# Deformable sampling: value and offset loads issued from ScalarE's queue, exponentials ahead of the hats

**Profile.** The page is one execution under the profiler, slowest core; times in us unless marked ns, Lnnn a source line. Parts: engine busy times, 40 slices in busy tenths (PEclk is TensorE's granted clock), DMA queues, the critical chain, the costliest instruction groups (busy, mean ns, idle before and its releaser), DMA issues. The chain is left out here.

```text
span 7474.2 us, 179904 instructions
## 1 busy us (share of the span) xinstructions
PE 5389.9 (72%) x66770; PEld 4301.0 (58%) x66770; DVE 4610.0 (62%) x9867; ACT 3105.4 (42%) x6093; POOL 2061.0 (28%) x1846
## 2 busy tenths in 40 slices
PE   5773554444545757777779987476888888887999
PEld 3442443333433434444459985355777777776999
DVE  4775776767774755555556652134666666665666
ACT  2333443434432235555532222024666666663222
POOL 2445766666662310101011110001111111111111
PEclk7886777777777989999989998688999999998999
DMA  4223444444443210000011113642000000001111
GB/s 99 80 83 94 139 137 134 138 135 138 139 135 92 88 48 22 24 23 24 21 42 39 44 33 55 121 65 62 15 15 15 15 15 15 15 15 36 40 44 37
DMA packets 415948, 473.27 MB, mean 63 GB/s; under 512 B 233236, under 2 KB 370617, under 8 KB 405067
## 3 DMA queue, kind: packets, MB, share of 16 engines
q1 hardware_dynamic: 415371, 466.06, 23.1%
HBM read 297.07 MB, written 181.69 MB: 64 GB/s over the span
## 5 line engine op out<-in xcount | busy, mean ns | idle before, releaser
L1178 PE MATMUL sa_y_ps<-sa_band,sa_v 64*32 64x112 f32 x25088 | 668.3, 369 | 858.6 <-DMA sa_v<-xp 834.7
L828 POOL TENSOR_TENSOR sa_part<-sa_hat,sa_hatm 112x400 f32<-112x400 f32 x1008 | 1054.4, 1084 | 533.0 <-DVE sa_hatm L990 533.0
L1178 PEld LDWEIGHTS sa_y_ps<-sa_band,sa_v 64*32 64x32 f32 x25088 | 560.0, 127 | 965.7 <-issue 951.2
L1567 ACT ACTIVATE m_hT<-m_hp,m_b 128x448 f32<-128x448 f32 x504 | 320.3, 636 | 748.6 <-PE m_hp L102 538.9
L1001 DVE TENSOR_TENSOR sa_wt_ps<-sa_wt_ps,sa_part 112x400 f32<-112x400 f32 x1008 | 580.4, 576 | 26.2 <-ACT sa_wt_ps L1120 11.1
L100 PE MATMUL m_yp<-m_w_high,m_h_high 128*112 128x256 f32 x1792 | 506.1, 282 | 0.0
L101 PE MATMUL m_yp<-m_w_low,m_h_high 128*112 128x256 f32 x1792 | 502.1, 280 | 0.0
L102 PE MATMUL m_yp<-m_w_high,m_h_low 128*112 128x256 f32 x1792 | 502.0, 280 | 0.0
L100 PE MATMUL sp_g_ps<-sp_x_high,sp_wq_high 128*128 128x260 f32 x1176 | 402.9, 343 | 123.0 <-ACT sp_kB L2955 107.3
L2798 POOL TENSOR_TENSOR sp_rstd<-sp_mv,sp_half 128x1 f32<-128x1 f32 x98 | 54.0, 551 | 1290.3 <-DVE sp_mv L2848 1290.3
L1135 ACT ACTIVATE sa_yT<-sa_y_ps,sa_sides 128x224 f32<-128x224 f32 x112 | 50.1, 447 | 811.0 <-PE sa_y_ps L1178 811.0
(11 more groups left out here) (249 smaller groups left out, 14130.3 us busy)
## 6 DMA issues: line engine op xcount, KB each, us to landing
sa_band<-sheets SPq DMA_DIRECT2D x448, 154.0 KB, 3.0
sheets<-sa_wt SPq DMA_DIRECT2D x224, 171.5 KB
sa_band<-sheets SPq DMA_DIRECT2D x224, 112.0 KB, 2.7
m_xt<-one SPq DMA_DIRECT2D x56, 448.0 KB
two<-m_yo SPq DMA_DIRECT2D x56, 448.0 KB
sa_band<-sheets SPq DMA_DIRECT2D x224, 98.0 KB, 3.0
om<-fr_oms SPq DMA_DIRECT2D x14, 1512.0 KB, 6.9
sa_om<-om SPq DMA_DIRECT2D x112, 189.0 KB, 3.0
```

The costliest lines, as they stand in the source:

```text
L828: pool.tensor_tensor(part[:, two, k].rearrange("p s (t g) -> p s t g", g=GROUPS), gx.to_broadcast(shape), gy.to_broadcast(shape), ALU.mult ...
L1178: ins = pe.matmul(to[:, c], v_sb[rows, (q + dx) % RING, group * GC:(group + 2) * GC], band[rows, q % 2, :, at:at + 2].rearrange("p y g -> ...
L1567: nc.scalar.activation(hT[:, c], hp[:, (k * HC + c) % 4, 0:MT], ACT.Gelu, bias=b1_sb[:, c:c + 1]).then_inc(h_ready, 1)
```

**Timings so far.**

| | before |
|---|---|
| time, median of 3 runs | 7473.86 us (7470.82 to 7488.56) |
| the profiled execution: its own time | 7475.77 us |
| its span | 7474.2 us |
| mean granted TensorE clock | 0.873 |
| busy over the span: PE, DVE, ACT, POOL | 72%, 62%, 42%, 28% |
| PE idle before L1178, ended by the DMA of sa_v | 834.7 us |

**Task.**

```python
B, H, W, C, G = (4, 56, 56, 256, 16); K = 9; GC = C // G
def _dcn(x, ...):
    xp = x @ w_in + b_in
    x1 = depthwise_conv_3x3(x) ; x1 = _gelu(_ln(x1, ln_dw_g, ln_dw_b))
    offset = x1 @ w_off + b_off
    mask = softmax((x1 @ w_mask + b_mask).reshape(B, H, W, G, K), axis=-1)
    y = _dcnv3_core(xp, offset, mask)
    return y @ w_out + b_out
def _dcnv3_core(x, offset, mask):
    # for every pixel, group and tap: px = gx + dx + off_x, py = gy + dy + off_y,
    # the four neighbours of (px, py), bilinear weights, zero outside the image
    for cx, cy in ((x0, y0), (x0 + 1, y0), (x0, y0 + 1), (x0 + 1, y0 + 1)):
        wgt = (1 - jnp.abs(pxf - cx)) * (1 - jnp.abs(pyf - cy))
        v = jnp.take_along_axis(xg, idx, axis=1)
        acc = acc + (wgt * valid)[..., None] * v
    return (acc * mask).sum(over the 9 taps)
x = x + gamma1 * _ln(_dcn(x, ...), ln1_g, ln1_b)
```

**Patch.** SyncE no longer loads values or offsets. ScalarE's own DMA queue does: the offsets of five columns on behind the hats, and, behind the take of column g's product, the values of the column eight on, which go into the slot that this product was the last to read. The loads ahead of the first column of each half become eight instead of six and are ScalarE's too. On ScalarE the exponentials of a column stand in front of its hats instead of behind them. On VectorE a tap's addition (the fifth) moves ahead of the product of hat and mask. The wait for column g's product in front of the value load is for the same count as the take's.

```diff
--- before.py
+++ after.py
@@ -714,12 +714,6 @@
                 wait(sp, centred, g - 3)
                 sp.dma_start(om_sb[:, q % 4], omv[g]).then_inc(om_ready[q % 4], 16)
 
-            def load_v(h, c, slot):
-                for b in range(2):
-                    first = (((c + h * WIDE) * 2 + b) * WIDE) * C
-                    sp.dma_start(v_sb[b * APART:(b + 1) * APART, slot], bass.AP(xp.tensor, first, [[C, PIECE], [PIECE * C, STEP], [1, C]]))\
-                        .then_inc(v_ready[slot], 16)
-
             def spread_out(g, q):
 
                 wait(sp, evicted, g + 1)
@@ -754,23 +748,9 @@
                         dst = ov[(n // CHUNKS) * 2 + b, r0:r0 + y1 - y0, bass.ds(c0, w)]
                         sp.dma_start(dst, src[b * SIDE + y0:b * SIDE + y1]).then_inc(stored[a], 16)
 
-            def enter(h):
-                if h == 0:
-                    for a in range(2):
-                        load_x(0, a)
-                if h:
-                    wait(sp, y_made, SIDE)
-                for c in range(SPAN - 1):
-                    load_v(h, c, c)
-
             def body(n, h):
                 for j in range(COLS):
                     g = n * COLS + j
-                    wait(sp, y_made, g - 1)
-                    load_v(h, (n - h * CHUNKS) * COLS + (j + SPAN - 1), (j + SPAN - 1) % RING)
-                    ahead = near(n, j, 5)
-                    if ahead:
-                        load_om(*ahead)
                     ahead = near(n, j, 1)
                     if ahead:
                         spread_out(*ahead)
@@ -794,10 +774,12 @@
                 sp.dma_start(dst, src).then_inc(w_ready, 16)
             for g in range(5):
                 load_om(g, g)
+            for a in range(2):
+                load_x(0, a)
             sp.wait_ge(emptied, 1)
             spread_out(0, 0)
             fold_back(0, 0)
-            walk(body, enter)(sp)
+            walk(body)(sp)
             for a in range(2):
                 store(NCH - 1, a)
                 sp.wait_ge(stored[a], NCH * 64)
@@ -1066,8 +1048,8 @@
                     tap(2)
                     do(divide, 3)
                     tap(3)
+                    tap(4)
                     do(weigh, 3)
-                    tap(4)
                     do(take, -2)
                     tap(5)
                     do(measure, -2)
@@ -1114,6 +1096,18 @@
                 act.wait_ge(centred, g + 1)
                 act.activation(mask[:, q], mask[:, q], ACT.Exp).then_inc(exped, 1)
 
+            def load_v(h, c, slot):
+                for b in range(2):
+                    first = (((c + h * WIDE) * 2 + b) * WIDE) * C
+                    act.dma_start(v_sb[b * APART:(b + 1) * APART, slot], bass.AP(xp.tensor, first, [[C, PIECE], [PIECE * C, STEP], [1, C]]))\
+                        .then_inc(v_ready[slot], 16)
+
+            def load_om(g, q):
+
+                act.wait_ge(hatted, g - 3)
+                act.wait_ge(centred, g - 3)
+                act.dma_start(om_sb[:, q % 4], omv[g]).then_inc(om_ready[q % 4], 16)
+
             def clear(g):
 
                 wait(act, evicted, g)
@@ -1134,20 +1128,37 @@
                 wait(act, o_made, g - 1)
                 act.activation(turned(q), half_of(q, 0), ACT.Identity, scale=sides[:, 0:1]).then_inc(y_halved, 1)
 
-            def body(n, h):
+            def enter(h):
+
+                wait(act, y_made, h * SIDE)
+                for c in range(RING):
+                    load_v(h, c, c)
+
+            def body(n, h, last=False):
                 for j in range(COLS):
-                    for step, d in ((weigh, 3), (exp, 3), (take, 0), (evict, 2)):
+                    for step, d in ((exp, 3), (weigh, 3), (load_om, 5), (take, 0), (evict, 2)):
                         at = near(n, j, d)
                         if at:
                             step(*at)
+                        if step == take and not (last and j >= 2 * MARGIN):
+
+                            act.wait_ge(y_made, n * COLS + j + 1)
+                            load_v(h, (n - h * CHUNKS) * COLS + (j + RING), j)
 
             clear(0)
+            enter(0)
             for g in range(3):
+                exp(g, g)
                 weigh(g, g)
-                exp(g, g)
             for g in range(2):
                 evict(g, g)
-            walk(body)(act)
+            for h in range(2):
+                if h:
+                    enter(h)
+                body(h * CHUNKS, h)
+                with act.Fori(h * CHUNKS + 1, (h + 1) * CHUNKS - 1) as n:
+                    body(n, h)
+                body((h + 1) * CHUNKS - 1, h, True)
 
         @block.tensor
         def _(pe):
```

**Effect.** The kernel now needs 0.62% less time.

The changed kernel takes 7430.25 us (median of 4 runs, 7424.88 to 7442.63) against 7481.2 us for the kernel before in the same comparison: a ratio of fast runs of 0.9938, 95% interval 0.9924 to 0.9952 (the quotient of the two medians is 0.9932). The forecast was 7340 us with a range of 7275 to 7420 us; the gain is about 50 us, not 134. The traced execution after is the slowest of its four (7442.63 us; the traced one before took 7475.77), so the traces account for a part of the 50 us: the sampling stage ends 37 us earlier in them.

What follows compares the result with a forecast made beforehand. The prediction took two nearly level sampling-stage loops to bound ordinary columns, SyncE and transfers those with stores or residual loads. Gaining 112 x 1.2, about 134 us, with other stages unchanged, gave 7340 us, between 7275 and 7420 us.

Steps and rivals of the forecast that it cites:

- two loops that were nearly level: Sampling stage: one through ScalarE and VectorE, closing every 12.34 us; one spanning two columns, 22.3 us from evict to take.
- The ScalarE and VectorE loop: Sampling stage, evict through hats, exponential, softmax, nine taps to next evict: 12.34 us falls by 1.37 to about 11.0 us.
- An ordinary column falls to about 11.3 us: Sampling-stage column without store or residual load: from 12.34 to about 11.3 us, set by 22.7 us over two columns.
- the values' landing: End of the two-column loop: product started 3.6 us after the last fold issue; band landing 2 to 3, gain about 1.
- the loop over two columns: Evict, spread, eight fold issues, values' issues and landing, product, take: 22.3 us, less 1, plus 1.4, is 22.7 us.
- The price put on the two load issues: On ScalarE between take and evict: two issues, 1.4 us on SyncE, added to the loop over two columns.
- Columns with a store or a residual load gain the same 1 to 1.5 us: Sampling stage, where SyncE and transfers bind: same gain, for issues gone from the queue against those now delaying the evict.
- the sum: Sampling stage: 112 columns x 1.2 us, about 134 us gained; other stages unchanged.
- The rival of the forecast: Sampling stage: band lands late, ScalarE issues add 1.7 us to 42 columns, rest gain 0.35; about 7520 us; slower 0.06.

**Why the prediction was right in its direction and wrong in its size.**

**Main cause.** The change takes one limit off each of two loops that were nearly level, VectorE's wait for the exponential and SyncE's load issues, and it needs both: with the exponentials moved alone the kernel kept its time (ratio 0.9996, 0.9986 to 1.0005), with the loads moved alone it took 28 us more, with both it gained about 50 us (ratio 0.9938). The gain ends so early because two further limits stand right behind. First, in the columns around a store the band's last packets wait for the store's rows, which move one after another for 18 to 21 us (shown in the last section). Second, VectorE's instructions with both inputs in SBUF, the on-chip memory, wait for GpSimd's running instruction. With each store cut to one row, and so most of the output left out, the change gained 37 us (7257.91 to 7220.66 us), and the changed kernel another 73 us (to 7148.16 us) once GpSimd's products were cut to a fifth as well, which leaves out four of five horizontal shifts. With the products cut and the stores left whole the changed kernel stayed within the uncertainty of its time (7424.48 against 7430.25 us). So each of the two limits hides what lies behind the other. The kernel before with cut products and small stores was not run, so how much of the 110 us is the change's own and how much the cut products' stays open.

**"The ScalarE and VectorE loop falls by the 1.37 us wait, to about 11.0 us": wrong.** The forecast took VectorE's 1.37 us of waiting off the column and left every other duration as it was. The wait went, 181.4 to 7.6 us over the stage, but VectorE does not run at 11.0. With the stores' transfers out of the way its column closed in 11.9 us with VectorE busy for 96% of it. The subtraction of the maximum had grown from a mean of 0.51 to 0.88 us and the division from 0.30 to 0.54 us. With GpSimd's products cut to a fifth they took 0.31 and 0.30 us. The slip was to take a VectorE instruction's duration from a trace as fixed: it depends on how much of GpSimd's running instruction is left. Of the 112 divisions before 110 ran while GpSimd was idle, after the change 38.

**"An ordinary column falls to about 11.3 us, as the values' landing comes off the loop over two columns and two issues come in": nearly right, 11.5 us on average (12.3 before).** The landing gave what was estimated, about 1 us: from the last issue of the band's read-back to the product it is 2.5 us instead of 3.6. The average is made of uneven steps, 9.8 us right behind the columns of a store, where VectorE is ahead of its evicts, and then about 12. The price put on the two load issues between ScalarE's take of a product and its evict (the copy of the next weights out of PSUM) was real: with them behind the evict the kernel took 7412.94 us, 17 us less.

**"Columns with a store or a residual load gain the same 1 to 1.5 us": this is the step that failed, and the larger part of the error.** Four such columns took 67.8 us before and 69.4 after, a loss of 0.4 us each. Issues taken off SyncE's queue bought nothing there, since SyncE then waited for the stores to land: 93.2 us before, 162.6 after. The band read back behind a store reached TensorE 11.8 us after its last issue before and 11.7 us after (medians of 26), for its last packets stand behind the store's. And these columns take back what the ordinary ones save, because the products cannot start until the band lands. The forecast counted 9.6 us a body of eight, half of it here; it was 1.9 us: 3.5 gained in the four ordinary columns, 1.6 lost around the stores. Mending this step alone would not have saved the forecast: with small stores the change gained 37 us and no more, as then VectorE's pace of 11.9 us holds in every column.

**Left out of the sum: the start.** ScalarE loads the first values while SyncE still prepares the first band, and the ninth column's product starts 9 us earlier.

**The rival of the forecast**, that the band lands as late as the values did and the issues on ScalarE only slow the late columns, is half true. Behind a store the band was as late as before, and with the loads' move alone four columns around the stores took 70.2 us instead of 67.8. In the other columns the product came 1.1 us earlier behind the last issue. The rival did not decide the sign because the exponentials moved too; the forecast had not asked what either part does alone, and with one of them costing 28 us, that its direction came out is partly luck.

**What to carry to other kernels.**

When loops are nearly level, price each part of a change against the next limit, and test whether a part alone can gain at all. Sum columns or tiles by kind: where a wait ends with the landing of a transfer, issues taken off that queue only lengthen the wait; and look at that transfer packet by packet, for it may run on a small part of the DMA engines. Before a wait is counted as gained, look at what runs beside the instructions that will slide into it.

**What the runs showed of the hardware.**

A VectorE instruction with both inputs in SBUF that starts while a GpSimd product runs ends shortly after that one does: 0.16 us after it at 112x144 elements, 0.28 us at 112x256 (the kernel after's multiplies and adds of norm and residual, 232 that start beside a product). At 1891.44 us the subtraction starts in the kernel after; the running GpSimd product ends at about 1892.28 (mean 1.084 us, the next is on record from 1892.22), and the subtraction at 1892.44. In either kernel 110 of the 112 subtractions start beside a running GpSimd instruction; they end 0.16 to 0.17 us after it, and their duration follows its remaining time with a correlation of 1.00. GpSimd's rows around it, first product and division partner:

```profile
1891.21 2.15 POOL L810 TENSOR_TENSOR sa_part<-sa_hat,sa_hatm 112x400 f32<-112x400 f32 x2
```

```profile
1896.92 1.05 POOL L810 TENSOR_TENSOR sa_part<-sa_hat,sa_hatm 112x400 f32<-112x400 f32 x1
```

The second ends at 1897.97, the division that started at 1897.46 ends at 1898.14. The taps' additions, with one input in PSUM, take 0.58 us whether GpSimd runs or not. The Trainium skill says it in SBUF — State Buffer, Who interferes with whom: "A DVE instruction with two SBUF inputs contends with a GpSimd instruction that reads SBUF, not with one that only writes it". The traces agree on instructions that read SBUF, with these numbers; no run here shows such an instruction beside a GpSimd one that only writes.

The slow landing behind a store is not a full DMA path but a store that moves row after row. In the changed kernel's column around a store (columns as above; the last two rows are parts of the second):

```profile
1798.00:1804.00 6.00, 0.00 (x0) 0.00 (x0) 5.86 (x11) 3.95 (x8) 5.53 (x6) 0.53 0.66 191
1804.00:1810.00 6.00, 0.00 (x0) 0.00 (x0) 5.23 (x12) 0.00 (x0) 4.72 (x5) 0.50 0.21 66
```

```profile
1804.00:1806.00 2.00, 0.00 (x0) 0.00 (x0) 2.00 (x5) 0.00 (x0) 0.72 (x1) 0.50 0.07 27
1806.00:1808.00 2.00, 0.00 (x0) 0.00 (x0) 1.93 (x6) 0.00 (x0) 2.00 (x3) 0.50 0.08 30
```

While TensorE waits for the band, from 1804 to 1808 us, the DMA engines are busy for 0.07 to 0.08 of the time and move 27 to 30 GB/s, against 155 GB/s in the columns with small stores. One of 16 engines would show as 0.06. The trace's packet records (start, duration and size of each packet) fit that. The store's four pieces, 53 and 3 rows for each of two images, are 112 packets of 4096 bytes. Apart from a few at its start they run one after another at 0.16 us each, from 1787.97 to 1807.47 us. Of the band's 128 packets 120 are over by 1801.10; the last eight start right behind the store's last packet, at 1807.47, run one after another to 1809.99, and the product starts at 1810.94. All 26 stores with a band behind them look like this, in both kernels. The store's packets take 18.1 us before and 19.6 us after (medians). In the shown column after the change, packets of the offsets' load from ScalarE's queue fall into the gaps between the store's. So the band waits for the store on one engine's share of its packets, as far as these records tell. A store cut into other rows, or one on another queue, was not tried.
